# Reaction-diffusion plus pooled attention on one core: where the neighbour sums, squares and carry rows are made

### What is the reference?

```python
def _L0_cond_ref(y, zX, zY, zR, dx, dy):          # dx = dy = 1
    lap_x = (yp_x[:, :, :-2] - 2.0 * y + yp_x[:, :, 2:])    # reflected at the edges
    lap_y = (yp_y[:, :-2, :] - 2.0 * y + yp_y[:, 2:, :])
    return zX * lap_x + zY * lap_y + zR * y * (1.0 - y)
x = x + _L0_cond_ref(x, ...)                      # x is (2, 2048, 512), float32
attn_in = jnp.tanh(jnp.einsum('bsd,da->bsa', x, W1) + b1)   # W1 is (512, 128)
scores = jnp.einsum('bsa,a->bs', attn_in, v)
p = softmax(scores over the allowed positions)    # prefix, postfix or cloze mask by itok
out = x + jnp.einsum('bjl,bld->bjd', p, x) / cnt
```

### What does the change do?

- GpSimd adds the neighbours straight from the loaded tile xin, unscaled, and does nothing else for an inside pair. ScalarE makes only the square. VectorE does the rest in `evict`: for an inside pair two passes in place of one (square times -zR onto the stencil, in PSUM; then the sides times zX, into X1), for an aside pair three passes as before, the last of which now multiplies by zX.
- Carries: in a round those of the first two pooled sums are made by ScalarE, those of the other two by VectorE. An `output` waits for a ScalarE carry of its own tile, and a `pooled` for the carry two before it, on the semaphore of whoever made it.
- The start: no `first_pair`; all three tri are built at once, by way of PSUM; pairs 1 and 3 use U in place of xps (`home`), so that a stencil waits for the pair that last used its place (`gone`); vb, vabs and tfrow (`columns`) are made by ScalarE; the first W1 product is made in two halves, ahead of the loop; `warm` has 6, 5 and 4 products in place of 4, 5, 5 and 5; scores(0) wait for `decision`; W1 is loaded after pair 2 in place of before it.
- The round: `stencil(2k+4)` stands ahead of scores(k); factor_of_x, the squares, the GpSimd sums and `evict` of aside pairs are made half a round to a round earlier. The xin slots are freed by GpSimd's sums in place of ScalarE's scaling.

```diff
+        def by_act(j):
+            return j % GB < 2 or j >= LAST - GB
+
...
+        def home(p):
+            return U if p in (1, 3) else xps
+
+        def gone(p):
+            return {1: 0, 2: 1, 3: 2}.get(p, p)
+
...
+            def squared(p):
+                w = len(tiles_of(p))
...
                 if p >= 3:
-                    act.wait_ge(s_lr, p - 2)
...
-                nc.scalar.activation(to, to, ACT.Copy, scale=nzR[:, n:n + 1]).then_inc(s_sq, 1)
+                    act.wait_ge(s_ev, p - 2)
+                nc.scalar.activation(sq[:, p % 3, 0:w, :], xin[:, p % XS, 0:w, :], ACT.Square).then_inc(s_sq, 1)
...
+                for h in range(2):
+                    x_there(act, p, h)
+                act.wait_ge(s_ev, gone(p))
                 act.wait_ge(s_tri, 2)
-                nc.scalar.activation(xps[:, :, :], xin[:, p % XS, :, :], ACT.Identity,
+                nc.scalar.activation(home(p)[:, :, :], xin[:, p % XS, :, :], ACT.Identity,
...
                 act.wait_ge(s_U, j + 1)
+                act.wait_ge(s_T, to + 1)
                 nc.scalar.activation(X1[at:at + 1, to, :], bank(j)[0:1, :], ACT.Copy).then_inc(s_cz, 1)
 
...
+            squared(0)
+            squared(1)
+            columns()
+            squared(2)
             for i in (0, 1):
                 keep_x1T(i)
-            square_scaled(2)
+            factor_of_x(3)
...
-            x_scaled(3)
+            squared(4)
...
+                if k >= 1:
+                    carry(j)
+                    carry(j + 1)
+                if 2 * k + 6 < PAIRS:
+                    squared(2 * k + 6)
                 exp(k)
                 if k + 1 < KG:
                     for i in group(k + 1)[2:4]:
                         keep_x1T(i)
                 else:
                     exp_last()
+                if 2 * k + 5 in ASIDE:
+                    factor_of_x(2 * k + 5)
                 weights(k)
...
-                src, to = xs[:, p % 2, 0:w, :], lr[:, p % 3, 0:w, :]
-                pool.wait_ge(s_xs, p + 1)
...
+                src, to = xin[:, p % XS, 0:w, :], lr[:, p % 3, 0:w, :]
+                for h in range(w):
+                    x_there(pool, p, h)
...
-            for p in range(1, 4):
+            for p in range(5):
                 local(p)
             for k in range(KG):
-                if 2 * k + 4 < PAIRS:
-                    local(2 * k + 4)
                 if 2 * k + 5 < PAIRS:
                     local(2 * k + 5)
                 sums(k)
+                if 2 * k + 6 < PAIRS:
+                    local(2 * k + 6)
...
             def tridiagonal(n):
-                link(vec.tensor_scalar(tri[:, n, :], ident[:, :], cdia[:, n:n + 1], None, ALU.mult))
-                vec.scalar_tensor_tensor(out=tri[:, n, :], in0=offd[:, :], scalar=z[:, 1, n:n + 1], in1=tri[:, n, :],
+                by = U[:, 0, n * P:(n + 1) * P]
+                link(vec.tensor_scalar(by, ident[:, :], cdia[:, n:n + 1], None, ALU.mult))
+                vec.scalar_tensor_tensor(out=tri[:, n, :], in0=offd[:, :], scalar=z[:, 1, n:n + 1], in1=by,
                                          op0=ALU.mult, op1=ALU.add).then_inc(s_tri, 1)
...
             def evict(p):
+                w, n, to = len(tiles_of(p)), kind(p), home(p)[:, 0:len(tiles_of(p)), :]
                 if p in ASIDE:
...
+                    m = aside(p)
+                    dve.wait_ge(s_u, m)
+                    vec.tensor_tensor(to, to, xin[:, p % XS, :, :], ALU.mult).then_inc(s_ux, 1)
+                    dve.wait_ge(s_ux, m)
+                    dve.wait_ge(s_ud, m)
+                    vec.scalar_tensor_tensor(out=to, in0=sq[:, p % 3, :, :], scalar=z[:, 1, n:n + 1], in1=to,
+                                             op0=ALU.mult, op1=ALU.add).then_inc(s_vert, 1)
+                    dve.wait_ge(s_vert, m)
+                else:
+                    m = inside(p)
+                    dve.wait_ge(s_A, m)
+                    dve.wait_ge(s_sq, m)
+                    vec.scalar_tensor_tensor(out=to, in0=sq[:, p % 3, 0:w, :], scalar=nzR[:, n:n + 1], in1=to,
+                                             op0=ALU.mult, op1=ALU.add).then_inc(s_sqd, 1)
+                    dve.wait_ge(s_sqd, m)
+                dve.wait_ge(s_lr, p + 1)
+                vec.scalar_tensor_tensor(out=X1[:, 2 * p:2 * p + w, :], in0=lr[:, p % 3, 0:w, :], scalar=z[:, 0, n:n + 1], in1=to,
+                                         op0=ALU.mult, op1=ALU.add).then_inc(s_ev, 1)
...
+                if j < LAST and by_act(j):
+                    dve.wait_ge(s_cz, act_carries(j))
...
             def middle(j):
                 for m in (0, 1):
-                    carry(j + m)
+                    if not by_act(j + m):
+                        carry(j + m)
...
             tridiagonal(0)
-            first_pair()
-            columns()
-            tokens()
+            tridiagonal(1)
+            tridiagonal(2)
+            evict(0)
             evict(1)
+            evict(2)
             biases()
+            evict(3)
             decision()
-            evict(2)
             first_carries()
...
-                evict(2 * k + 3)
                 if k >= 1:
                     middle(j)
                 evict(2 * k + 4)
                 if k >= 1:
                     middle(j + 2)
+                if 2 * k + 5 < PAIRS - 1:
+                    evict(2 * k + 5)
                 factors(k)
-                if k == 2:
-                    tridiagonal(2)
...
-                if p == 1:
-                    pe.wait_ge(s_st0, 1)
-                elif p >= 2:
-                    pe.wait_ge(s_ev, p)
-                pe.wait_ge(s_tri, n + 1)
+                pe.wait_ge(s_tri, 1 if p == 0 else 3)
+                if gone(p) >= 1:
+                    pe.wait_ge(s_ev, gone(p))
...
-                    last = mm(xps[:, h, :], tri[:, n, :], xin[:, p % XS, h, :], start=True, stop=True)
+                    last = mm(home(p)[:, h, :], tri[:, n, :], xin[:, p % XS, h, :], start=True, stop=True)
...
+                else:
+                    pe.wait_ge(s_fast, 1)
                 for b, i in enumerate(group(k)):
...
-            warm(5)
             stencil(1)
+            warm(4)
             for i in (0, 1):
                 turn(i)
+            stencil(2)
...
-            warm(5)
             for i in (2, 3):
                 turn(i)
-            stencil(2)
+            w1_product(0, slice(0, 2 * P))
+            w1_product(0, slice(2 * P, GB * P))
...
-                w1_product(k)
+                if k >= 1:
+                    w1_product(k)
...
-                if 2 * k + 3 < PAIRS - 1 and 2 * k + 3 not in ASIDE:
-                    stencil(2 * k + 3)
...
                 if k >= 1:
                     pooled(j)
                     pooled(j + 1)
+                if k >= 1 and 2 * k + 4 < PAIRS:
+                    stencil(2 * k + 4)
                 scores(k)
...
-                if 2 * k + 4 < PAIRS:
+                if k == 0:
                     stencil(2 * k + 4)
```

More of the change, by code:

```diff
@@ L25 @@
 OS = 6
-WARM = 4
+WARM = 6
 ORDER = (0, 2, 1, 3)
@@ L227, in inside, with act_carries, dve_carries @@
             return p + 1 - aside(p)
+        def by_act(j):
+            return j % GB < 2 or j >= LAST - GB
+        def act_carries(j):
+            return sum(by_act(q) for q in range(j + 1))
+        def dve_carries(j):
+            return j + 1 - act_carries(j)
+        def home(p):
+            return U if p in (1, 3) else xps
+        def gone(p):
+            return {1: 0, 2: 1, 3: 2}.get(p, p)
         def loads_of(p, h):
@@ L295, in _ @@
             load(1)
+            load(2)
             sp.dma_start(W1s[:, :, :], W1.rearrange("(c p) a -> p c a", p=P)).then_inc(s_w, 16)
-            for p in range(2, 2 * XS - 1):
+            for p in range(3, 2 * XS - 1):
                 load(p)
@@ L332, in x_scaled @@
                 if p >= 3:
-                    act.wait_ge(s_lr, p - 2)
[L334 to L348, removed]
-                to = sq[:, p % 3, 0:w, :]
-                nc.scalar.activation(to, to, ACT.Copy, scale=nzR[:, n:n + 1]).then_inc(s_sq, 1)
+                    act.wait_ge(s_ev, p - 2)
+                nc.scalar.activation(sq[:, p % 3, 0:w, :], xin[:, p % XS, 0:w, :], ACT.Square).then_inc(s_sq, 1)
             def factor_of_x(p):
                 n = kind(p)
-                act.wait_ge(s_ev, p)
+                for h in range(2):
+                    x_there(act, p, h)
+                act.wait_ge(s_ev, gone(p))
                 act.wait_ge(s_tri, 2)
-                nc.scalar.activation(xps[:, :, :], xin[:, p % XS, :, :], ACT.Identity,
+                nc.scalar.activation(home(p)[:, :, :], xin[:, p % XS, :, :], ACT.Identity,
                                      bias=cdia[:, n:n + 1], scale=nzR[:, n:n + 1]).then_inc(s_u, 1)
@@ L509, in above_below @@
                 pool.wait_ge(s_near[m % 2], near_loaded(p))
-                if p - 3 > 0:
-                    pool.wait_ge(s_loc, inside(p - 3) - 1)
```

(16 more changed lines are left out.)

112 lines of the change are left out of this document (22 added, 90 removed).

### What did one profiled run look like?

One profiled execution on the slowest core, in us unless ns is written; L12 is line 12 of the kernel. 1 busy time (PEld: TensorE's weight loads), 2 busy tenths in 40 slices (PEclk: granted clock), 3 DMA queues, 4 the chain that ended last, 5 costly groups with the idle time before them and its releaser, 6 DMA issues.

```text
span 129.3 us, 1783 instructions
## 1 busy us (share of the span) xinstructions
PE 116.4 (90%) x460; PEld 69.2 (54%) x460; DVE 94.4 (73%) x156; ACT 84.0 (65%) x133; POOL 74.8 (58%) x86
## 2 busy tenths in 40 slices
PE   6799899399899999999909999999999999999960
PEld 5747764292457255755606455754765575466410
DVE  5769919710697699689996499769959997339770
ACT  1669966975599698769706098769887645136330
POOL 5526989999179959936991029955994610001000
PEclk9999999955999999999985699999999999999998
DMA  2999895580449977986059566964041404504564
GB/s 84 268 320 376 313 323 182 169 316 4 162 143 265 289 242 231 319 262 200 1 168 321 174 226 198 338 235 152 8 132 57 141 18 142 167 3 155 164 205 156
DMA packets 13860, 24.66 MB, mean 191 GB/s; under 512 B 1490, under 2 KB 2004, under 8 KB 13848
## 3 DMA queue, kind: packets, MB, share of 16 engines
q1 hardware_dynamic: 13836, 24.52, 58.3%
q10 hardware_dynamic: 12, 0.00, 0.0%
HBM read 16.13 MB, written 8.39 MB: 190 GB/s over the span
## 4 chain that ended last, share of the span: by engine, by line
PE 61%; DVE 12%; issue 8%; POOL 6%; ACT 4%; DMA 3%; SPq 2%; ACTq 0%; DVEq 0%; POOLq 0%
PE U L976 15%; PE hps L929 14%; PE xps L911 11%; PE tps L919 10%; PE sps L945 4%; DMA xin<-in_x 3%; POOL lr L498 3%; DVE X L662 2%; ACT xs L336 2%; POOL sq L514 2%; DVE outs L741 2%; ACT sq L343 2%; PE xps L976 1%; DVE tri L622 1%; DVE tfrow L673 1%
## 5 line engine op out<-in xcount | busy, mean ns | idle before, releaser
L498 POOL TENSOR_TENSOR lr<-xs 128x1020 f32<-128x1020 f32 (+1 forms) x16 | 29.4, 1837 | 0.0
L929 PE MATMUL hps<-x1T,W1s 128*128 128x512 f32 x64 | 29.3, 600 | 0.0
L976 PE MATMUL U<-X,M 128*128 128x512 f32 x60 | 29.0, 605 | 0.0
L662 DVE TENSOR_TENSOR X<-xps,lr 128x1024 f32<-128x1024 f32 (+1 forms) x9 | 10.5, 1165 | 19.1 <-PE xps L911 19.0
L366 ACT ACTIVATE x1T<-tps 128x512 f32<-128x512 f32 x33 | 18.1, 592 | 8.3 <-PE tps L919 7.6
L911 PE MATMUL xps<-xin,tri 128*128 128x512 f32 x38 | 22.5, 721 | 0.0
L741 DVE SCALAR_TENSOR_TENSOR outs<-U,fac,X 128x512 f32<-128x512 f32 x30 | 21.9, 731 | 0.7 <-ACT X L413 0.6
L919 PE MATMUL tps<-ident,X 128*128 128x128 f32 x132 | 19.3, 293 | 3.4 <-DVE X L654 3.2
L714 DVE COPY X<-U 1x512 f32<-1x512 f32 x28 | 18.8, 671 | 4.6 <-PE U L976 4.6
L505 POOL TENSOR_TENSOR lr<-lr,sq 128x1024 f32<-128x1024 f32 (+1 forms) x9 | 20.2, 2248 | 2.2 <-ACT sq L350 1.0
L919 PEld LDWEIGHTS tps<-ident,X 128*128 128x128 f32 x132 | 16.6, 154 | 7.9 <-issue 4.2
(11 more groups left out here) (106 smaller groups left out, 122.1 us busy)
## 6 DMA issues: line engine op xcount, KB each, us to landing
out<-outs SPq DMA_DIRECT2D x32, 252.0 KB
xin<-in_x SPq DMA_DIRECT2D x30, 256.0 KB, 3.3
ab<-in_x SPq DMA_DIRECT2D x28, 256.0 KB, 4.3
xin<-in_x SPq DMA_DIRECT2D x2, 252.0 KB
W1s<-in_L_cond_W SPq DMA_DIRECT2D x1, 256.0 KB, 4.7
xin<-in_x SPq DMA_DIRECT2D x2, 66.0 KB
out<-outs SPq DMA_DIRECT2D x2, 64.0 KB
xin<-in_x SPq DMA_DIRECT2D x6, 2.0 KB
```

The source lines that it names most:

```text
L498: pool.tensor_tensor(to[:, :, 1:D - 1], src[:, :, 0:D - 2], src[:, :, 2:D], ALU.add).then_inc(s_lr, 1)
L929: last = mm(hps[:, :], W1s[:, c, :], x1T[:, k % 2, c, :], start=(c == 0), stop=(c == DC - 1))
L976: mm(bank(j), weights, X1[:, i, :], start=True, stop=True).then_inc(s_U, 1)
```

### What were the times without the change?

| | us |
|---|---|
| three runs | 129.27, 132.22, 132.41 (median 132.22) |
| the profiled execution | 131.05 |
| its span, first to last instruction | 129.3 |
| TensorE / VectorE / ScalarE / GpSimd busy | 116.4 / 94.4 / 84.0 / 74.8 |
| mean granted TensorE clock | 0.943 |

### What was predicted before the run?

TensorE was taken to bound the later rounds, VectorE with its feeders the start and round 3. Span 129.3 - 5.4 - 6.3 = 117.6, plus 1.75 outside the span: 119.4 us; range 117.0 to 124.0.

### What happened to the run time?

New time over old: 0.9189, so faster.

Four runs of the changed kernel took 119.21 to 119.79 us, median 119.28, against 131.41 us for the kernel before (four runs, 129.27 to 132.41). The ratio is 0.9189, with a 95% interval of 0.9098 to 0.9279. The profiled execution took 119.3 us with a span of 117.6; forecast were 119.4 and 117.6.

The account below looks back on a forecast made before the run.

Parts of the forecast that it names:

- Round 3, -6.3: Long round 3: tridiagonal(2) on VectorE stands behind a GpSimd sum; building all tri early by PSUM saves 6.3 us.
- The start, -5.4: Up to round 2: scores(0) start at 23.2 in place of 25.48, round 2 at 40.3 in place of 45.74, saving 5.4 us.
- VectorE's loop, 11.2: VectorE's loop in a round: 11.2 us, under TensorE's 11.63 by 0.4; rival that it replaces TensorE's: 122.9 us, chance 0.08.
- The clock did not fall: Rival at the 1.9 us wait before scores(0): the clock falls again, costing 3.2 us, 122.6 us; chance 0.24.
- The cdia case: Rival at the start: GpSimd's first sum gets ahead of cdia, holding stencil(0) up to 1.9 us, 121.3 us; chance 0.10.
- The slower case: Rival in the rounds: VectorE's new passes stand behind GpSimd's sums, 4.1 us longer a round, 144 us; chance 0.02.
- The case of more gain: Rival at stencil(0): the clock is already at the upper level there, so 1.0 us more goes, 118.3 us; chance 0.06.

Follow-up runs that it names:

- experiment 3: Changed kernel with all carries of the rounds on VectorE, ScalarE keeping only the last four: 119.32 us median against 130.81 for the kernel before, ratio 0.9217.
- experiment 9: Changed kernel with unread work put back in rounds 1 to 6, one GpSimd sum and five ScalarE copies each: 119.78 us against 131.11 for the kernel before.
- Experiment 1: Kernel before with all three tridiagonal matrices built at the start and none in round 2: 124.33 us median against 130.81 unedited, ratio 0.9641.
- experiment 2: Changed kernel with tridiagonal(2) put back behind the factors of round 2, SBUF to SBUF: 118.44 us against 130.81 for the kernel before, ratio 0.9207.
- Experiment 4: Changed kernel with stencil(4) in front of scores(0), waiting only for pair 2 to leave its PSUM place: 115.32 us against 130.81 for the kernel before.
- experiment 5: Changed kernel with the decision in front of evict(3) on VectorE: 117.4 us against 131.11 for the kernel before, ratio 0.9041.
- experiment 7: Changed kernel with four one-column memsets in front of cdia on VectorE: 124.65, 125.11, 125.35 and 120.56 us against 131.11 for the kernel before.
- experiment 8: Changed kernel with one more 1.2 us VectorE pass over U before the decision: 121.13, 121.5, 122.64 and 128.86 us against 131.11 for the kernel before.

### Why was the prediction right?

**What bounds it.** TensorE at 11.63 us a round and no cheaper: rounds 2 to 5 of the changed kernel show it, and experiments 3 and 9, in which VectorE, ScalarE and GpSimd had more to do, have the same 11.63.

**Round 3, -6.3.** Right in cause and size. Experiment 1 gains it alone in the kernel before (round of 11.62; 6.31 in the profiled runs), and experiment 2 shows that it was GpSimd's work beside it and not the place. The prediction gives a number only for the first of the two instructions; the second stood for 2.54 us more. That the way by PSUM avoids it is seen in all three tri of the changed kernel: they are built at 0.35 us an instruction while GpSimd sums pair 0. In experiment 1 they go from SBUF to SBUF, and there GpSimd had no sum yet.

**The start, -5.4.** Right step by step: scores(0) forecast at 23.2 and seen at 23.14, stencil(4) 24.95 and 24.94, stencil(6) 34.75 and 34.85, round 2 40.3 and 40.45. Experiment 4 shows the chain by taking a link out (2.97 for 2.95), and experiment 5 that the decision is the link before scores(0) and is worth 0.95, because evict(3) stands right behind it. One term was off: stencil(0) starts at 6.96, not 6.79, with the small inputs later; it took 2.79 for 2.89 and ended at 9.75 for 9.68. The prediction's division of the gain does not hold: it gives 3.2 of it to the low clock, but all that went behind the start of scores(0) is 2.95 (17.31 us from there to round 2, 20.26 before), and 2.34 went ahead of it. Most of the 2.34 is that the first W1 product starts 2.02 earlier (16.96 for 18.98). How much each edit of the start gives, no run here separates.

**VectorE's loop, 11.2.** The forecast gave it 0.4 to spare; the trace shows 0.76, since two carries and two outputs take 2.52 us (85.93 to 88.45) and not 2.8. The split of the carries is not what makes the loop fit: without it (experiment 3) the rounds are the same.

**The rivals.** The clock did not fall in any of the changed kernel's first four runs (mean granted clock 1.0), but it does at the same wait of 1.69 in the profiled run of experiment 3. So the case was real; its price is 1.7 and not 3.2, because the granted clock stays at 0.50 for 3.4 us there and stayed for 6.8 before. The cdia case is real as well: the last step of cdia began 0.16 us ahead of GpSimd's first instruction on xin, where the prediction had 0.1, and experiment 7 shows what happens with 0.5 us more in front of it. The Trainium skill (SBUF — State Buffer, section "SBUF: two separate sides") says that of a VectorE instruction with two inputs in SBUF and a GpSimd instruction that reads SBUF, whoever starts first holds the shared port pair for its whole instruction; the trace of experiment 7 agrees, 1.89 us for three columns. One row of the kernel before does not: the second instruction of tridiagonal(2) is recorded at 61.26, 0.03 us ahead of the addition at 61.29, and yet it is the one that stood; recorded starts as close as that do not tell who holds it. The slower case did not come: the new passes took 1.28 to 1.29 also beside GpSimd's sums. The case of more gain is most likely the 118.0 of two runs; no trace of those two was kept.

That the total came within 0.1 us is in part luck. The forecast took stencil(0) to be as long as before and the clock not to fall behind scores(0), and the profiled run had both; runs here differ by 1.2 us with the first and by 1.7 with the second.

What stays open is when the clock falls: after waits of 1.69 us it fell in experiments 3 and 7 and not in five other profiled runs, and after the longer wait of experiment 8 it fell in some runs and not in one.

### What carries over to other kernels?

Where one engine is full, its time goes in the places where it waits, and a single small instruction on another engine can make such a place: here two instructions on a 128x128 tile cost half of the gain. Follow the chain of a start link by link before moving work between engines; the work that this change took from ScalarE and GpSimd was worth nothing in the rounds, while one stencil moved into a wait is worth another 3 us (2.97 in experiment 4). A wait on the engine that is full costs its length and can cost the clock behind it.

### What did the runs show that I had not expected?

- stencil(0) takes 1.90 to 1.98 us in some runs and 2.79 to 3.21 in others with the same list of TensorE before it; a run differs by about 1.2 us with that. What differs ahead of it is when the product of the small inputs starts: at 4.05 to 4.11 us in the six profiled runs with the short one, at 4.14 to 4.26 in the four with the long one (experiment 7 among them). No run changes that alone.
- The mean granted clock does not show this. The trace's record of the granted clock begins with its rise to the upper level, and the views print 1.00 for the time ahead of it. It begins at 8.74 us in the changed kernel, inside stencil(0), and ahead of stencil(0), at 4.0 to 6.8 us, in the six runs with the short one.
- A VectorE instruction on three columns stood for 1.89 us behind a GpSimd sum, as long as a large one.
- The low clock after a wait slowed about one stencil (3.18 and 3.51 us in place of 1.88) in experiments 3 and 8, and lasted for 5.7 to 6.8 us in the kernel before.
